# Attention with split-precision products on one core: nine pieces of four tiles per head, even queries first, and a gate by tanh

## The chip, the cores and the metric

The kernel runs on one core of one Trainium2 chip. The metric is the device time of one execution in microseconds. Before the change three runs gave 968.61, 971.37 and 972.35 us (median 971.37). The profiled execution took 972.82 us, and its span, from the first instruction to the last, is 971.1 us.

## The reference

Inputs: x of 4 x 1024 x 128, weights for 16 heads of 64 columns, a projection of 1024 x 128, and a gate layer with an int4-like weight and a rank-16 addition.

```python
xn = layernorm(x)
q, k, v = xn @ Wq + bq, xn @ Wk + bk, xn @ Wv + bv            # per head, 64 columns
scores = (q @ k^T) / 8, masked above the diagonal
att = softmax(scores) / 8
z = att @ v                                                    # (b, h, s, d)
s = z.reshape(b, s, h * d) @ proj                              # a plain reshape, without a transpose
g = silu(xn @ w_int4 + bias + (xn @ a) @ b)
out = x + s * g
```

The reshape takes 16 consecutive queries of one head into one row of 1024. A pair of heads gives 128 rows of the output.

## The kernel before, in words

**Units.** The work is cut into 32 units; a unit is one batch and one pair of heads. The sequence of 1024 is 8 tiles of 128. Everything is computed to nearly fp32 by splitting numbers into a high and a low part.

**Stages of a unit.** `qk`: four fp32 products of 512 columns (three matmuls each, L870 to L872) give K and Q of both heads; ScalarE writes the high half in f16 (KH, QH, L591), VectorE the low half (KL, QL, L769), and SyncE's DMAs lay them out for each head (KA, KB, QA, QB). `max`: per head 12 matmuls (L952) give high-half scores, from which VectorE takes row maxima (L689 with the causal mask, L692 without); `maxT` (L975) transposes them, VectorE writes `neg_max` (L822, L824), and two small DMAs (L456) put it as rows into QB. `score`: keys on partitions, queries on columns, in pieces of up to four tiles; two matmuls per segment (L897, L898) into one of two banks. ScalarE takes exp (L567) into `probs` (4 slots), GpSimd clears what is above the diagonal in masked pieces (L552), ScalarE copies to f16 `p_hi` (L577, 5 slots), GpSimd subtracts to `p_lo` (L501). `pv`: for each tile of queries three products with V1 and V2 (L928), p as the weights, 65 or 64 columns, accumulated in one bank for each half of the queries. `z`: VectorE's reciprocal of the sums (L704) and one multiplication of 128 x 256 (L709). `zT`, `zT_copy`, `proj`: four transposes per half, two ScalarE copies with a stride (L605), and the projection (L987). `gate`: three matmuls, VectorE adds the bias (`g_y`, L854), GpSimd bounds it from below (`g_low`, L514), ScalarE takes exp(-y) (`g_exp`, L634), GpSimd adds 1 (`g_den`, L519), VectorE takes the reciprocal (`g_div`, L859), GpSimd multiplies (`g_silu`, L523). `out`: VectorE (L832), GpSimd's addition of x (L527), a DMA (L463).

**Even and odd queries.** The output's layout wants even and odd queries apart. Before, this is done when p is read as weights: the columns of a pair of tiles are read with a step of two (L921), so that each product has the even or the odd queries of two tiles. If a segment begins at an odd tile, the first 128 columns of the pair are zeros kept in front of each p slot, and the product is made all the same.

**Pieces.** A head has 36 tiles on or below the diagonal, dealt out in ten pieces: six of four tiles and four of three. Half 0 of the queries (tiles 0 to 3) is in pieces 0 to 2, half 1 in pieces 3 to 9.

```python
PIECES = [[(0, 0, 4)], [(1, 1, 3)], [(3, 3, 1), (2, 2, 2)],
          [(0, 4, 4)], [(1, 4, 4)], [(2, 4, 4)], [(3, 4, 4)], [(4, 4, 4)], [(5, 5, 3)], [(7, 7, 1), (6, 6, 2)]]
```

**Order of the work.** Each engine runs its own list, in order. The lists are made from tables of keys: `AT` has for each engine and kind of step one key per number of the step, to which 20 per unit is added (`UNIT = 2 * NPC`); `V_AT` does the same for V, and `ONCE` holds the steps that happen once (the start, the weights of each pair, layer norm of batches 1 to 3). The steps are sorted by key. Keys set only the order on an engine; semaphores set the times. Four banks are dealt out in turn to qk, v, max, maxT, zT, proj and the rest, from the same keys. An engine that comes to a step whose input is missing waits, with all that stands behind it.

Of the kernel before, what the change touches and what calls it, by code (L numbers as in the profile page):

```python
# [8 lines left out]
F16 = mybir.dt.float16  # L9
ALU = mybir.AluOpType  # L10
# [18 lines left out]
PIECES = [[(0, 0, 4)], [(1, 1, 3)], [(3, 3, 1), (2, 2, 2)],  # L29
          [(0, 4, 4)], [(1, 4, 4)], [(2, 4, 4)], [(3, 4, 4)], [(4, 4, 4)], [(5, 5, 3)], [(7, 7, 1), (6, 6, 2)]]  # L30
assert all(s0 % 2 == 0 or n == 0 for piece in PIECES for n, (_, s0, _) in enumerate(piece))
NPC = len(PIECES)
FIRST_OF, LAST_OF = {0: 0, 1: 3}, {0: 2, 1: 9}
# [3 lines left out]
for _i in range(4, T):  # L37
# [8 lines left out]
G_LOW = -87.0  # L46
# [18 lines left out]
        "score": (-0.56, 0.41, 1.1, 2.52, 2.72, 3.67, 6.1, 6.1, 8.91, 10.15, 12.52, 12.62, 12.73, 15.08, 15.13,  # L65
            17.09, 17.16, 17.79, 18.14, 18.85),
        "pv": (5.56, 6.2, 9.42, 9.88, 10.38, 11.8, 12.71, 16.09, 16.1, 16.37, 16.64, 17.54, 17.88, 18.73, 18.95,
            19.76, 20.71, 22.7, 23.06, 23.61),
        "max": (-8.68, -7.99, -7.42, -7.29, -6.09, -6.09, -5.14, -4.59, -4.32, -3.87, -3.83, -3.55, -3.2, -2.74,
            -2.14, -1.63, -1.14, 0.2, 0.55, 1.24, 2.91, 3.58, 5.09, 5.27),  # L70
        "maxT": (-2.69, 6.22),
        "qk": (-18.25, -17.54, -17.54, -13.98),
        "zT": (19, 27.63),
        "proj": (31.04,),
        "gate": (21.31,),
    },
    "act": {
        "score": (-0.21, 0.47, 1.53, 2.09, 3.04, 3.04, 7.12, 8.29, 9.37, 9.54, 12.85, 12.86, 13.16, 14.19, 14.76,
            15.46, 16.91, 17.64, 17.95, 19.43),
        "split": (1.14, 1.65, 2.31, 2.61, 3.34, 5.95, 7.86, 9.95, 11.66, 12.05, 13.9, 13.9, 14.51, 14.59, 14.77,  # L80
            17.43, 18.71, 19.34, 19.44, 20.23),
        "qk": (-18.83, -18.37, -17.55, -14.38),
        "zT_copy": (20.06, 28.84),
        "g_exp": (25.06,),
    },
    "dve": {
        "max": (-10.59, -10.57, -10.31, -10.2, -9.7, -9.7, -8.7, -8.7, -8.42, -8.26, -8.26, -8.21, -8.14, -7.97,
            -6.53, -4.97, -2.82, 0.42, 0.86, 0.96, 1.98, 2.18, 2.83, 3.05),
        "qk_lo": (-18.4, -18.07, -17.79, -15.67),
        "z": (8.45, 12.49, 14.46, 23.53),  # L90
        "neg_max": (-7.83, 5.87),
        "g_y": (21.08,),
        "out": (29.53,),
        "g_div": (26.33,),
    },
    "pool": {
        "score": (1.11, 1.69, 1.99, 3.69, 4.62, 4.94, 4.94, 10.41, 10.68, 11.64, 12.11, 12.32, 12.43, 17.77, 17.77,
            17.77, 17.77, 18.03, 18.03, 19.36),
        "split": (2.29, 2.29, 6.33, 9.68, 9.68, 10.04, 10.52, 11.66, 11.78, 12.14, 12.92, 14.19, 14.19, 14.19, 15.03,
            15.3, 19.03, 19.55, 21.24, 21.49),  # L100
        "g_low": (22.36,),
        "g_den": (30.12,),
        "g_silu": (31.48,),
        "out": (41.86,),
    },
    "sp": {
        "qk": (-44.48, -32.96, -27.76, -27.27),
        "neg_max": (-13.48, -6.21),
        "out": (31.92,),
        "lo": (-31.59, -28.63, -27.24, -19.68),  # L110
# [5 lines left out]
        "v": (6, 8.58),  # L116
    },
    "act": {
        "v1": (4.93, 9.94),
    },  # L120
    "dve": {
        "v2": (4.26, 9.23),
# [18 lines left out]
        (397.68, "xT", 0, 7), (-102.81, "w_scale", 0, 0), (-53.02, "w_scale", 1, 0), (8.45, "w_scale", 2, 0),  # L141
# [916 lines left out]
```

## Time and profile before

| | before |
|---|---|
| runs, median (lowest to highest) | 971.37 us (968.61 to 972.35) |
| profiled execution | 972.82 us, span 971.1 us |
| mean granted clock of TensorE | 0.986 of full |
| busy: PE, POOL, ACT, DVE | 904.3, 869.3, 806.7, 730.8 us |
| DMA | 59.12 MB, mean 61 GB/s |

PE is TensorE's matmuls, PEld its weight loads, DVE VectorE, ACT ScalarE, POOL GpSimd, SP SyncE. "Busy" is the time in which an engine has at least one instruction under way. Matmuls overlap in the array, so the mean length of one is longer than the distance between two, and a busy PE is not PE at its peak.

### The profile page before, as it was taken

Reading aid. Unit: us, or ns where it says so; the run is one execution under the profiler, and the core shown is the slowest. Engines: PE = TensorE matmul, PEld = TensorE weight load, DVE = VectorE, ACT = ScalarE, POOL = GpSimd, SP = SyncE. Lnnn points to the kernel's source line nnn. Section 1 sums busy time; section 2 is a strip of 40 time slices with the busy share of each in tenths; the row PEclk is TensorE's granted clock in tenths of the full one; section 3 lists DMA queues with packets and bytes.
Section 4 is the critical chain, followed back from the end, with each engine's and each line's share of the span. In section 5 each row is a group of like instructions: output and inputs, shape, how many; then the busy total and the mean of one; then the engine's idle time right before and its main releaser. Section 6 shows DMA issues by size and latency. Waiting matters only on the chain.

```text
span 971.1 us, 31963 instructions
## 1 busy us (share of the span) xinstructions
PE 904.3 (93%) x11554; PEld 656.5 (68%) x11554; DVE 730.8 (75%) x2167; ACT 806.7 (83%) x1683; POOL 869.3 (90%) x1205
## 2 busy tenths in 40 slices
PE   3888998999999998999999998999999999999996
PEld 2456765677677676677777765767777777777764
DVE  8887886778777885877877786877788778777761
ACT  2578977799888887988898886889898888888984
POOL 2178999799999999999999899999999999999996
PEclk9999999999999999999999999999999999999998
DMA  4323321332222333122333320333322223333300
GB/s 110 79 59 72 72 45 42 70 70 59 48 49 56 92 70 70 38 50 55 70 71 70 91 52 20 70 70 69 68 59 50 47 60 70 70 70 70 70 6 6
DMA packets 50941, 59.12 MB, mean 61 GB/s; under 512 B 13648, under 2 KB 26208, under 8 KB 50784
## 3 DMA queue, kind: packets, MB, share of 16 engines
q1 hardware_dynamic: 50784, 57.08, 26.2%
q8 instruction: 92, 1.51, 0.7%
q14 instruction: 65, 0.53, 0.2%
HBM read 4.36 MB, written 2.10 MB: 7 GB/s over the span
## 4 chain that ended last, share of the span: by engine, by line
PE 62%; POOL 11%; DVE 8%; issue 6%; DMA 5%; SPq 4%; ACT 3%; POOLq 0%; DVEq 0%; ACTq 0%
PE bank L928 17%; PE bank L952 11%; PE bank L897 9%; PE bank L898 8%; POOL p_lo L501 6%; PE bank L870 4%; DMA QA<-QH 4%; SPq L415 3%; PE bank L987 3%; PE bank L872 3%; PE bank L871 3%; DVE bank L689 3%; POOL xn L533 2%; PE bank L981 2%; POOL probs L552 1%
## 5 line engine op out<-in xcount | busy, mean ns | idle before, releaser
L501 POOL TENSOR_TENSOR p_lo<-probs,p_hi 128x512 f16<-128x512 f32 (+1 forms) x640 | 667.5, 1063 | 23.5 <-ACT p_hi L577 18.8
L567 ACT ACTIVATE probs<-bank 128x512 f32<-128x512 f32 (+1 forms) x640 | 342.8, 554 | 75.8 <-PE bank L898 56.1
L577 ACT ACTIVATE p_hi<-probs 128x512 f16<-128x512 f32 (+1 forms) x640 | 364.9, 591 | 27.3 <-PE bank L928 15.6
L928 PEld LDWEIGHTS bank<-V,p_hi 128*128 128x128 f16 x5120 | 292.0, 99 | 92.0 <-issue 5.8
L928 PE MATMUL bank<-V,p_hi 128*128 128x65 f16 (+1 forms) x5120 | 311.0, 194 | 5.8 <-POOL p_lo L501 5.6
L689 DVE CUSTOM_DVE_ANT_0 bank<-bank,causal 128x128 f32<-128x128 f32 (+3 forms) x512 | 251.5, 496 | 80.3 <-PE bank L952 74.2
L928 PE MATMUL bank<-V,p_lo 128*128 128x65 f16 x2560 | 294.0, 194 | 0.0
L897 PE MATMUL bank<-QA,KA 128*128 128x512 f16 (+3 forms) x768 | 239.8, 329 | 10.5 <-ACT probs L567 8.5
L898 PE MATMUL bank<-QB,KB 67*128 67x512 f16 (+3 forms) x768 | 246.1, 329 | 0.0
L952 PE MATMUL bank<-KA,QA 128*128 128x512 f16 (+3 forms) x768 | 230.2, 329 | 13.1 <-DMA QA<-QH 7.7
L928 PEld LDWEIGHTS bank<-V,p_lo 128*128 128x128 f16 x2560 | 237.1, 98 | 0.0
L692 DVE TENSOR_REDUCE mx_half<-bank 128x1 f32<-128x512 f32 x256 | 175.6, 686 | 15.1 <-PE bank L952 14.0
L552 POOL TENSOR_SCALAR_AFFINE_SELECT probs<-probs 128x128 f32<-128x128 f32 (+1 forms) x384 | 125.0, 330 | 52.8 <-ACT probs L567 50.5
L952 PEld LDWEIGHTS bank<-KA,QA 128*128 128x128 f16 x768 | 73.1, 98 | 67.7 <-DVE mx_half L689 12.0
L897 PEld LDWEIGHTS bank<-QA,KA 128*128 128x128 f16 x768 | 74.3, 98 | 58.6 <-ACT probs L567 27.5
L898 PEld LDWEIGHTS bank<-QB,KB 67*128 67x128 f16 x768 | 75.6, 98 | 19.7 <-issue 0.3
L769 DVE SCALAR_TENSOR_TENSOR KL<-bank,b_all,KH 128x512 f16<-128x512 f32 x64 | 47.9, 750 | 39.6 <-ACT KH L591 39.6
L987 PE MATMUL bank<-pj,zT 128*128 128x128 f32 x512 | 67.1, 286 | 1.3 <-ACT zT L605 1.3
L859 DVE RECIPROCAL g_div<-g_den 128x128 f32<-128x128 f32 x32 | 30.5, 953 | 49.9 <-POOL g_den L519 49.9
L987 PEld LDWEIGHTS bank<-pj,zT 128*128 128x128 f32 x512 | 61.9, 198 | 1.9 <-issue 1.8
L709 DVE TENSOR_TENSOR z<-bank,rden 128x256 f32<-128x256 f32 x128 | 54.3, 425 | 8.9
L870 PE MATMUL bank<-xT_hi,wT_hi 128*128 128x512 f32 x128 | 54.3, 424 | 3.9 <-DVE wT_lo L837 2.2
(120 smaller groups left out, 1069.0 us busy)
## 6 DMA issues: line engine op xcount, KB each, us to landing
QA<-QH SPq DMA_DIRECT2D x128, 128.0 KB, 2.4
KA<-KH SPq DMA_DIRECT2D x64, 128.0 KB, 2.3
KB<-KH SPq DMA_DIRECT2D x64, 128.0 KB, 2.4
KA<-KL SPq DMA_DIRECT2D x64, 128.0 KB, 2.4
QB<-QL SPq DMA_DIRECT2D x64, 128.0 KB, 2.3
out_dram<-out_sb SPq DMA_DIRECT2D x32, 64.0 KB, 2.0
QB<-neg_max SPq DMA_DIRECT2D x126, 2.0 KB
x_sb<-in_L_attn_x_dram SPq DMA_DIRECT2D x3, 512.0 KB, 5.3
```

Of the source, the lines that this page charges most:

```text
L501: inc(pool.tensor_tensor(out=p_lo[:, n % PART_SLOTS, P:P + cols], in0=probs[:, n % SLOTS, 0:cols], in1=p_hi[:, n % PART_SLOTS, P:P + cols] ...
L552: inc(pool.affine_select(out=diag, in_=diag, compare_op=ALU.is_ge, fill=0.0, base=0, pattern=[[0, len(segments)], [1, P]], channel_multipl ...
L567: inc(nc.scalar.activation(probs[:, n % SLOTS, 0:cols], score_ps[n % 2][:, 0:cols], ACT.Exp, scale=1.0 / SCALE), probs_ready)
L577: inc(nc.scalar.activation(p_hi[:, n % PART_SLOTS, P:P + cols], probs[:, n % SLOTS, 0:cols], ACT.Copy), p_hi_ready)
L689: ins = nc.vector.tensor_tensor_reduce(out=ps, in0=ps, in1=causal[:, HALF - keys:HALF], scale=1.0, scalar=LOW, op0=ALU.add, op1=ALU.max, a ...
L692: ins = nc.vector.reduce_max(to, ps, AX.X)
L870: mm(out, w_hi, m_hi, start=True, stop=False, **kw)
L897: mm(dst, KA[:, par, h, keys], QA[:, par, h, queries], start=True, stop=False)
L898: last = mm(dst, KB[0:D + 3, par, h, keys], QB[0:D + 3, par, h, queries], start=False, stop=True)
L928: last = mm(dst if v.shape[-1] == D + 1 else dst[:, 0:D], p, v, start=first, stop=x == len(products) - 1 and (j == i or j == i + 1), skip_ ...
L952: inc(mm(ps[:, 0:keys], QA[:, par, h, i * P:(i + 1) * P], KA[:, par, h, key0:key0 + keys], start=True, stop=True), maxes_ready)
L987: last = mm(ps[:, 0:E], zT[:, c, :, :].rearrange("p h a -> p (h a)"), pj[:, c * E:(c + 1) * E], start=c == 0, stop=c == 7)
```

## The change

The pieces become nine of four tiles; segments may begin at any tile, since every product of p and V now takes one tile alone. `UNIT` becomes 18 by the same formula. `TAKEN`, `FIRST_OF`, `LAST_OF` and `LAST_KEYS` are computed from the pieces. The zero columns in front of p go. Slots are counted over all units, since 18 is no multiple of 4 or 5.

The queries of each tile are now kept evens first: ScalarE's and VectorE's reads of the Q banks have a step of two (VectorE's in two instructions), the causal mask of the maxima and the pattern of GpSimd's mask follow. The means, which come out with evens on partitions 0 to 63 and odds on 64 to 127, are put together by VectorE in four multiplications of 64 partitions in place of one.

The gate is y/2 x (1 + tanh(y/2)): ScalarE's tanh, ScalarE's addition of 1, GpSimd's multiplication; the half is in VectorE's last factor (`v_half`). All keys in `AT`, `V_AT` and `ONCE` are other numbers.

```diff
+PIECES = [[(0, 0, 4)], [(3, 3, 1), (1, 1, 3)], [(2, 2, 2), (0, 4, 2)],
+          [(1, 4, 4)], [(2, 4, 4)], [(3, 4, 4)], [(4, 4, 4)], [(6, 6, 2), (0, 6, 2)], [(7, 7, 1), (5, 5, 3)]]
...
     "pe": {
+        "score": (-0.92, 0.35, 1.44, 1.94, 2.41, 3.03, 4.06, 5.74, 7.31, 9.9, 10.95, 13.5, 13.97, 13.97, 15.37,
+            15.37, 15.51, 15.51),
+        "pv": (5.67, 7.2, 7.91, 8.5, 8.74, 13.35, 13.35, 13.51, 14.34, 15.4, 15.53, 16.14, 16.14, 17.18, 18.73,
+            19.85, 20.68, 20.86),
+        "max": (-10.74, -10.46, -9.62, -9.31, -9.15, -9.15, -7.58, -6.74, -4.58, -4.38, -4.38, -3.97, -3.66, -2.9,
+            -2.88, -1.77, -1.11, 0.76, 1.31, 1.47, 1.8, 2.36, 2.44, 2.69),
+        "maxT": (-2.58, 4.31),
+        "qk": (-20.57, -20.57, -16.53, -16.53),
+        "zT": (18.68, 25.5),
+        "proj": (32.77,),
+        "gate": (24.72,),
...
     "dve": {
+        "max": (-10.6, -10.1, -9.96, -9.41, -9.36, -8.95, -8.44, -5.38, -4.78, -4.63, -4.57, -3.51, -3.08, -2.2,
+            -2.19, -0.05, 0.43, 0.58, 1.35, 1.46, 2.78, 3.24, 3.33, 3.54),
+        "qk_lo": (-19.57, -19.24, -15.18, -14.16),
+        "z": (15.12, 16.07, 17.39, 22.62),
+        "neg_max": (-2.14, 5.63),
+        "g_y": (25.02,),
+        "out": (33.57,),
...
+        def in_tiles(ap):
+            return ap.rearrange("p (t a two) -> p t a two", t=4, two=2)
+        def evens_first(ap):
+            return ap.rearrange("p (t two a) -> p t a two", t=4, two=2)
...
+                    diag = slot[:, 0:on_diagonal, :, :]
-                                           pattern=[[0, len(segments)], [1, P]], channel_multiplier=-1), masked_ready)
+                                           pattern=[[0, on_diagonal], [1, 2], [2, D]], channel_multiplier=-1), masked_ready)
...
-                elif kind == "g_low":
-                    inc(pool.tensor_scalar(g_low[:, :], gate_sb[:, par, :], G_LOW, None, ALU.max), g_low_ready)
-                elif kind == "g_den":
-                    inc(pool.tensor_scalar(g_den[:, :], g_exp[:, :], 1.0, None, ALU.add), g_den_ready)
...
-                    inc(nc.scalar.activation(g_exp[:, :], g_low[:, :], ACT.Exp, scale=-1.0), g_exp_ready)
+                    inc(nc.scalar.activation(g_tanh[:, :], gate_sb[:, par, :], ACT.Tanh, scale=0.5), g_tanh_ready)
+                    wait(act, g_tanh_ready, u, 1)
+                    inc(nc.scalar.activation(g_tanh[:, :], g_tanh[:, :], ACT.Copy, bias=1.0), g_tanh_ready)
...
-                    inc(nc.vector.reciprocal(g_div[:, :], g_den[:, :]), g_div_ready)
...
+                    to, ps = (QH, KH)[which][:, half * HALF:(half + 1) * HALF], turn_bank(turn)[:, :]
+                    if which == 0:
+                        to, ps = evens_first(to).rearrange("p t a two -> p t two a"), in_tiles(ps).rearrange("p t a two -> p t two a")
...
+                    if which == 0:
+                        parts = [(evens_first(to)[:, :, :, odd], in_tiles(ps)[:, :, :, odd], evens_first(hi)[:, :, :, odd])
+                                 for odd in range(2)]
...
-                ins = nc.vector.tensor_tensor(
-                    out=z[:, h, 2 * half:2 * half + 2, :].rearrange("p t (c d) -> p (t c) d", c=2), in0=ps[:, :, 0:D],
-                    in1=rden[:, half, :].unsqueeze(2).to_broadcast([P, 4, D]), op=ALU.mult)
+                for odd in range(2):
+                    rows = slice(odd * D, (odd + 1) * D)
+                    for below in range(2):
+                        ins = nc.vector.tensor_tensor(
+                            out=z[below * D:(below + 1) * D, h, 2 * half:2 * half + 2, odd * D:(odd + 1) * D],
+                            in0=ps[rows, below:4:2, 0:D],
+                            in1=rden[rows, half, below:4:2].unsqueeze(2).to_broadcast([D, 2, D]), op=ALU.mult)
...
+                        v1, v2 = V1[:, u // QUAD % 2, j, head, :], V2[:, u // QUAD % 2, j, head, :]
+                        for t in range(s0, s0 + w):
+                            hi, lo = p_hi[:, (u * 2 * NPC + n) % PART_SLOTS, at:at + P], p_lo[:, (u * 2 * NPC + n) % PART_SLOTS, at:at + P]
+                            dst = z_ps[t // 4][:, t % 4 * (D + 1):(t % 4 + 1) * (D + 1)]
+                            products = [(hi, v1), (hi, v2), (lo, v1)]
```

In the new `ONCE`, ScalarE's `v1` 0 (-32.26) stands ahead of the first `qk` copies (-20.3); before, it stood behind them (-15.67 against -18.83).

## Rows read from the trace of the kernel before

**Rows 1.** The page: busy us of each engine, share of the span, instructions.
```profile
PE 904.3 (93%) x11554; PEld 656.5 (68%) x11554; DVE 730.8 (75%) x2167; ACT 806.7 (83%) x1683; POOL 869.3 (90%) x1205
```
**Rows 2.** Busy by stretch: from:to us, length, each engine's busy us, clock, DMA.
```profile
720.00:820.00 100.00, 99.29 (x1320) 72.68 (x1319) 79.13 (x233) 89.82 (x188) 95.55 (x132) 1.00 0.31 68
```
**Rows 3.** Timeline of the SP queue: issues of the output, one per unit (start us, length).
```profile
723.32 0.58 SPq L463 DMA_DIRECT2D out_dram<-out_sb  x1
...
913.89 0.59 SPq L463 DMA_DIRECT2D out_dram<-out_sb  x1
```
**Rows 4.** Chain that ended last, in order of time (start us, us): PE back to back.
```profile
671.19 0.24 PE bank L871
671.43 0.23 PE bank L872
...
672.00 0.73 PE bank L928 x24
...
673.06 0.36 PE bank L928 x12
673.42 1.87 PE bank L987 x16
...
675.82 0.21 PE bank L897
676.03 0.22 PE bank L898
```
**Rows 5.** Groups of POOL by shape: count, busy us, mean ns, idle before them.
```profile
L501 POOL TENSOR_TENSOR p_lo<-probs,p_hi 128x512 f16<-128x512 f32 x384 | 441.7, 1160 | 20.2 <-ACT p_hi L577 16.0
L501 POOL TENSOR_TENSOR p_lo<-probs,p_hi 128x384 f16<-128x384 f32 x256 | 232.1, 916 | 3.4 <-ACT p_hi L577 2.8
L552 POOL TENSOR_SCALAR_AFFINE_SELECT probs<-probs 128x128 f32<-128x128 f32 x256 | 74.3, 292 | 42.2 <-ACT probs L567 40.8
L533 POOL TENSOR_SCALAR xn<-x_sb,mv 128x128 f32<-128x128 f32 x24 | 18.7, 794 | 0.0
L514 POOL TENSOR_SCALAR g_low<-gate_sb 128x128 f32<-128x128 f32 x32 | 17.0, 530 | 2.7
```
**Rows 6.** Groups of ACT by shape, and its one table load.
```profile
L605 ACT ACTIVATE zT<-bank,bv_col 128x256 f32<-128x256 f32 x128 | 53.2, 472 | 1.4 <-PE bank L981 1.4
L591 ACT ACTIVATE QH<-bank,b_all 128x512 f16<-128x512 f32 x64 | 44.6, 697 | 1.2 <-PE bank L872 1.1
L628 ACT ACT_TABLE_LOAD x1 | 1.3, 1283 | 0.8 <-PEq L1048 0.8
```
**Rows 7.** Groups of DVE by shape.
```profile
L709 DVE TENSOR_TENSOR z<-bank,rden 128x256 f32<-128x256 f32 x128 | 54.3, 425 | 8.9
L854 DVE TENSOR_TENSOR gate_sb<-bank,g_bias 128x128 f32<-128x128 f32 x32 | 9.1, 286 | 3.9 <-PE bank L872 3.9
L769 DVE SCALAR_TENSOR_TENSOR QL<-bank,b_all,QH 128x512 f16<-128x512 f32 x64 | 47.6, 744 | 0.4 <-ACT QH L591 0.3
L859 DVE RECIPROCAL g_div<-g_den 128x128 f32<-128x128 f32 x32 | 30.5, 953 | 49.9 <-POOL g_den L519 49.9
```
**Rows 8.** Table of waits: who waited for whom, total us, times, longest.
```profile
PEld bank L897 <- DMA QB<-neg_max: 3.0, 6, 0.9
PE bank L897 <- DMA QB<-neg_max: 1.7, 3, 0.6
```
**Rows 9.** Timeline around one maxT 0: PE, DVE, the SP queue, PE.
```profile
737.78 0.27 PE L975 MATMUL bank<-ident,mx 128*8 128x128 f32 x1 [0.17 <-DVE mx L697]
738.57 0.28 DVE L824 SCALAR_TENSOR_TENSOR neg_max<-bank,neg_max 8x128 f16<-8x128 f32 x1
738.88 1.40 SPq L456 DMA_DIRECT2D QB<-neg_max  x2
741.52 0.38 PE L897 MATMUL bank<-QA,KA 128*128 128x512 f16 x1
```
**Rows 10.** Timeline of ACT at the start.
```profile
22.98 0.68 ACT L591 ACTIVATE KH<-bank,b_all 128x512 f16<-128x512 f32 x1
26.23 0.60 ACT L582 ACTIVATE V<-bank 128x512 f16<-128x512 f32 x1 [0.29 <-PE bank L872]
```

More of the change, by code:

```diff
@@ L101 @@
[L101 to L104, printed above, removed]
+        "score": (-2.27, -1.03, 0.22, 0.67, 0.9, 3.88, 3.88, 4.05, 4.22, 5.2, 5.42, 6.2, 6.31, 8.75, 11.19, 12.89,
+            13.17, 13.82),
+        "split": (0.79, 1.55, 2.31, 3.44, 3.54, 3.91, 4.2, 4.96, 5.6, 6.37, 7.11, 12.83, 12.83, 12.83, 13.16, 14.89,
+            16.23, 16.72),
+        "g_silu": (23.02,),
+        "out": (38.15,),
     },
     "sp": {
-        "qk": (-44.48, -32.96, -27.76, -27.27),
@@ L108 @@
-        "neg_max": (-13.48, -6.21),
-        "out": (31.92,),
-        "lo": (-31.59, -28.63, -27.24, -19.68),
+        "qk": (-30.71, -26.26, -21.17, -19.27),
+        "neg_max": (-8.77, 1.5),
+        "out": (37.06,),
+        "lo": (-26.2, -25.58, -13.97, -11.5),
     },
@@ L478, in _ @@
             pool.memset(causal[:, :], 0.0).then_inc(s["ident_zero"], 1)
-            pool.wait_ge(s["ident_zero"], 2)
+            pool.memset(causal_odd[:, :], 0.0).then_inc(s["ident_zero"], 1)
+            pool.wait_ge(s["ident_zero"], 3)
             pool.affine_select(out=ident[:, :], in_=ident[:, :], compare_op=ALU.not_equal, fill=1.0, base=0,
                                pattern=[[-1, P]], channel_multiplier=1).then_inc(s["ident_ready"], 1)
-            pool.affine_select(out=causal[:, HALF - P:HALF], in_=causal[:, HALF - P:HALF], compare_op=ALU.is_ge,
-                               fill=LOW, base=0, pattern=[[-1, P]], channel_multiplier=1).then_inc(s["causal_ready"], 1)
+            tile = slice(HALF - P, HALF)
+            for low, first in ((causal[:, tile], 0), (causal_odd[:, :], 1 - P)):
+                pool.affine_select(out=low, in_=low, compare_op=ALU.is_ge, fill=LOW, base=first,
+                                   pattern=[[-1, P]], channel_multiplier=2).then_inc(s["causal_step"], 1)
             for column, power in enumerate((0.5, -0.5)):
@@ L547, in item @@
                     segments = PIECES[n % NPC]
[L548 to L549 removed]
+                    slot = probs[:, (u * 2 * NPC + n) % SLOTS, :].rearrange("p (t two a) -> p t two a", t=4, two=2)
+                    on_diagonal = sum(j == s0 for j, s0, _ in segments)
+                    diag = slot[:, 0:on_diagonal, :, :]
                     wait(pool, probs_ready, u, n + 1)
@@ L902, in item @@
                     h, k = n // NPC, n % NPC
-                    half = int(k >= FIRST_OF[1])
-                    first = k == FIRST_OF[half]
                     if u % QUAD == 0 and h == 0:
                         wait(pe, v2_ready, u // QUAD, max(j for piece in PIECES[:k + 1] for j, _, _ in piece) + 1)
-                    if first:
-                        wait(pe, z_stored, u, h * 2 + half + 1 - 2)
+                    for half in range(2):
+                        if k == FIRST_OF[half]:
+                            wait(pe, z_stored, u, h * 2 + half + 1 - 2)
@@ L911, in item @@
                     wait(pe, p_lo_ready, u, n + 1)
-                    at = P
+                    fresh = {half for half in range(2) if k == FIRST_OF[half]}
+                    head = u % QUAD * 2 + h
+                    at = 0
                     for j, s0, w in PIECES[k]:
-                        at -= s0 % 2 * P
-                        for i in range(s0 - s0 % 2, s0 + w, 2):
-                            for odd in range(2):
-                                c = (i // 2 % 2 * 2 + odd) * (D + 1)
-                                dst = z_ps[half][:, c:c + D + 1]
-                                cols = slice(at + odd, at + 2 * P, 2)
-                                hi, lo = p_hi[:, n % PART_SLOTS, cols], p_lo[:, n % PART_SLOTS, cols]
-                                head = u % QUAD * 2 + h
-                                v1, v2 = V1[:, u // QUAD % 2, j, head, :], V2[:, u // QUAD % 2, j, head, :]
-                                products = [(hi, v1), (hi, v2), (lo, v1)]
-                                for x, (p, v) in enumerate(products):
-                                    last = mm(dst if v.shape[-1] == D + 1 else dst[:, 0:D], p, v, start=first,
-                                              stop=x == len(products) - 1 and (j == i or j == i + 1),
-                                              skip_group_check=True)
-                                    first = False
-                            at += 2 * P
@@ new lines, in item @@
+                        v1, v2 = V1[:, u // QUAD % 2, j, head, :], V2[:, u // QUAD % 2, j, head, :]
[3 more added lines that the diff above has]
+                            products = [(hi, v1), (hi, v2), (lo, v1)]
+                            for x, (p, v) in enumerate(products):
+                                last = mm(dst if v.shape[-1] == D + 1 else dst[:, 0:D], p, v, start=t // 4 in fresh,
+                                          stop=x == len(products) - 1 and j == LAST_KEYS[t], skip_group_check=True)
+                                fresh.discard(t // 4)
+                            at += P
```

144 lines of the change are left out of this document (54 added, 90 removed), and 48 rows, old and new, of the table ONCE.

## The prediction
> **What bounds the kernel now.** I read the page's table of busy time first, then the stretch from 720 to 820 us engine by engine, the output DMAs as a clock of the units (each unit, two heads of one batch, ends in one), the chain that ended last, the groups by shape, and the table of waits. The first two show no single culprit: PE is busy 93% of the span, POOL 90%, ACT 83%, DVE 75%, and from 720 to 820 us PE 99.3, POOL 95.6, ACT 89.8 and DVE 79.1 of 100 us, at full clock [rows 1, 2]. A busy PE is not yet a PE at its rate, so I count its work by the pieces that the chain gives to matmuls back to back. From 723.32 to 913.89 us seven units pass, 27.2 us each [rows 3]. In one unit PE has: 240 products of p and V at 0.030 us (24 in 0.73), 7.2; the scores, 18,432 columns, at 0.217 us per 512, 7.8; the row maxima, half as many columns, 3.9; qk and v, 18 matmuls at 0.234, 4.2; proj, zT, maxT and gate, 29 matmuls at 0.11 to 0.12 (16 in 1.87), 3.3 [rows 4]. That is 26.5 of 27.2 us: in the undisturbed stretch PE is the bound and idles 0.7 us per unit. The span over 32 units is 30.3 us each, so the rest, some 100 us, is start, end, the weights of the first eight units and three places where POOL normalizes a batch, 8 x 0.79 us at a time [rows 5]. Per unit of 27.2 us the others have 26.0 (POOL), 24.4 (ACT) and 21.5 (DVE) by rows 2. POOL is hard behind PE; DVE alone has room, and 1.6 us per unit of it (49.9 over 32) is spent with its queue blocked on the gate's denominator [rows 7].
>
> **The change part by part.**
>
> Products of p and V. Before, an odd tile was computed as one of a pair, so a head had 40 tile products for 36 real ones. The new pieces take tiles singly: 36 x 3 x 64 = 6912 matmuls for 7680. 768 fewer at 0.030 us is 23 us of PE, 0.72 per unit [rows 4]. The weights are now read with step one. 65 columns at 2.4 GHz are 27.1 ns, and 512 columns stand 217 ns apart for 213 of columns, about 3 ns over in either case, so the old step of two cost nothing visible; I take 0, with an end of 1 ns per product (7 us gain) for the range. The scores get 52 matmuls per unit instead of 48, same columns: +0.01 us.
>
> Fewer, fuller pieces. POOL's subtraction: 12 x 1.160 + 8 x 0.916 = 21.25 us per unit becomes 18 x 1.160 = 20.88, -0.37 [rows 5]. ACT makes two exps and two copies fewer for the same columns; the fixed part of one is at most 0.25 (472 and 697 ns for 256 and 512 elements), so -0.7 to -1.0, I take -0.8 [rows 6]. The masks stay 384 and keep their sizes, with one more dimension in the pattern. No row shows that; I take no change, and 20% of 292 ns and more (25 us of POOL, 0.8 per unit) as the bad end.
>
> Gate. POOL loses g_low and g_den, 0.53 each by g_low's row (g_den is the same size): -1.06 per unit [rows 5]. DVE loses a reciprocal of 0.95 [rows 7]. ACT trades an exp for a tanh and a copy of the same 128 elements, 472 less 128 x 0.88 = 0.36 at most: +0.36. One table load of 1283 ns stands in the whole trace [rows 6]. If tanh lives in another set than exp, there are two loads per unit; that is a rival below. DVE's blocked 1.6 us goes.
>
> Queries evens first. ACT's QH read has a step of two in the bank. Its zT copy already reads a bank with a step of eight: (697 - 472) / 256 is 0.88 ns per element, hence no penalty, 0 [rows 6]. DVE's QL becomes two instructions of 256: 744 less 256 x 1.09 (425 and 286 ns for 256 and 128) is 465 each, so +0.19 us for each of two halves, +0.4 per unit [rows 7]. No DVE row has a strided bank read; the low end is 0, the high end a doubled time per element, +1.1 us per unit more. The Trainium skill, "SBUF — State Buffer", the paragraph on cachelines under its table of ports, says that PSUM has 8-byte lines and that non-contiguous patterns there slow matmuls down. Taken to mean reads by other engines too, it would put me at the high end, 35 us of DVE more; the zT row speaks against it on ACT.
>
> Means by DVE. One tensor_tensor of 128x256 at 425 ns becomes four of 64 partitions and 128 elements. The nearest row, a DVE op on 128 elements from a bank, is 286 ns [rows 7], and one on 8 partitions takes 0.28 too [rows 9], so fewer partitions save nothing. 4 x 0.286 - 0.425 = +0.72 us, four times per unit: +2.9, 92 us in all. Ends: 0.25 each if they overlap (+2.3 per unit), 0.425 each (+5.1). The Trainium skill, "VectorE: DVE Perf Modes", section "Two Vector instructions with no wait between them", says that an instruction whose input or output starts in another quadrant than the last one's starts only when all earlier ones have finished. That speaks against the low end; the value I use has no overlap anyway.
>
> Engines after, per unit: PE 25.8, POOL 26.0 - 0.37 - 1.06 = 24.6, ACT 24.4 - 0.8 + 0.36 = 24.0, DVE 21.5 + 2.9 + 0.4 - 0.95 = 23.9. PE stays the bound, but DVE's slack of 5.7 us falls to 2 or 3.
>
> **Waits on the new order.** All queues are rewritten, so I follow the tightest loops with the new keys. (a) maxT 0 to the next unit's first score. Before: maxT at 737.78, DVE's second neg_max at 738.57, SP's two issues from 738.88 for 1.40, the score at 741.52: 3.6 us after maxT, so landing takes at most 1.2 [rows 9]. After: between them PE has qk 0 and 1 (1.4), scores 16 and 17 (0.87), pv 10 to 12 (1.1), two maxima (0.4): 3.8 us. But DVE comes to neg_max over a z (0.16 + 1.15), an out (0.35) and maxima: some 0.2 to 0.4 us later than now. Break-even, up to 0.3 us late. (b) max 23 over maxT 1 to the second head's first score. PE has 7.0 us of work from max 23. DVE needs 1.1 (maximum and merge), QL 0.9, z 1.3, neg_max 0.6, then SP 1.4 and the landing, 1.2 as in (a) to 2.4 (twice that, for a queue of copies ahead of it): 6.5 to 7.7. Late by 0 to 0.7. (c) z of half 1 to the next head's half 1, which now starts two pieces after half 0: DVE needs 2.0 us after maxT 0, PE has 2.6 us of work. Fits. Behind a late score everything on PE waits; stalls of this kind are 4.7 us in total now [rows 8]. I take +0.25 us per unit for the loops and a fuller DVE: +8 us.
>
> **Outside the steady part.** ACT now has the copy of V tile 0 ahead of both KH copies. Before, KH started at 22.98 and V at 26.23 [rows 10]; PE's v 0 follows qk 0, qk 1 and the second w, so KH waits 1 to 2 us longer, and with it the first maxima: +1.5 us. At the three norm places POOL is the bound and brings 1.4 us each, less what PE's saving already counts (0.7): -2 us.
>
> **Sum.** The profiled execution took 972.8 us, 1.7 over its span and 1.4 over the median of 971.4. 972.8 - 23 + 8 + 1.5 - 2 = 957, or 956 against the median.
>
> **The rivals.**
> A. The waits don't grow: the unblocked DVE queue and POOL's 1.4 us pay for the longer z, and idle time shrinks by 0.15 us per unit. 972.8 - 23 - 5 + 1.5 - 2 = 944. For it: POOL was the second bound. Against: DVE's load grows by 2.4 us.
> B. The saving on PE is eaten. Loops (a) and (b) are both late by their middle (0.15 + 0.35) and DVE's lag adds the rest up to 0.7 per unit: 971, give or take 4. For it: two loops without margin. Against: margins as thin were met before with 4.7 us of stalls.
> C. Slower, by one mechanism: DVE's z and strided QL at their upper ends (0.425 each, +1.1), so that DVE has 21.5 + 5.1 + 1.5 - 0.95 = 27.1 us per unit; with the 0.7 us that PE as the bound idles now, 27.8 instead of 27.2: +19 us, 990. It decides once DVE's load is over some 26.5 us per unit, a z instruction of 0.39 us. Against: 286 ns in the nearest row.
> D. Tanh costs table loads: 2 x 1.283 x 32 = 82 us of ACT, which would have 26.6 us per unit and stall the exps' chain twice: near 1000. The Trainium skill, "ScalarE: Activation LUTs", section "Table sets: the hidden batching unit", lists tanh in exp's set, so that one load would do. No run shows it yet.
>
> **How the numbers follow.** Forecast (950 to 964) 0.5, A 0.22, B 0.13, C 0.12, D 0.03. Range: from A less the 7 us of the weights, 937, to C's near side, 976. Within 0.5% (966.5 to 976.2; a measurement of this kernel can hardly tell more from no change) lies B but for its edge: 0.12; slower 0.13; faster 0.75.
>
> **What would show it.** L928's successor with 6912 matmuls, still 24 in 0.73 us; POOL busy 820 to 830 us, without g_low and g_den; one table load; 512 rows of z with 280 to 300 ns each, DVE busy near 800; 128 rows of QL near 465 ns; the output DMAs 26.5 to 26.8 us apart in the late stretch. The sum falls if z takes over 0.39 us, if PE's waits for QB<-neg_max or for DVE's maxima grow past 20 us, or if a second table load appears.

## The result, and the profile after

The changed kernel takes 932.83 us (median of 3 runs, 932.67 to 935.74), before 971.37: a ratio of 0.9602, 95% interval 0.9576 to 0.9628. It is faster by 38.5 us; the spans of the two profiled executions, 971.1 and 930.9 us, differ by 40.2. The forecast was 956, the range 937 to 976, so the sign is right and the time lies below the range, and below rival A's 944 too.

The page of the changed kernel, its busy times (beside [rows 1]):

```profile
span 930.9 us, 30679 instructions
PE 873.6 (94%) x10914; PEld 640.0 (69%) x10914; DVE 802.1 (86%) x2585; ACT 802.3 (86%) x1587; POOL 830.8 (89%) x1077
```

POOL and DVE came nearly as forecast: POOL 830.8 (820 to 830 was said), DVE 802.1 (near 800). ACT fell by 4.4 us, where the terms of the prediction (0.8 less, 0.36 more per unit) make 14. The rows of its exps and copies by themselves fell by 23.5 us in sum, 0.73 per unit and so near the 0.8; busy time, which counts overlapping rows once, fell by less. PE has fallen by 30.7, though the products left out are 23 us of its work, and its time outside "busy" fell as well, from 971.1 - 904.3 = 66.8 to 930.9 - 873.6 = 57.3. Short gaps between matmuls can hide in the busy row, because a matmul's row is longer than the distance to the next: 0.38 us for 512 columns [rows 9], where the next one starts 0.21 to 0.22 later [rows 4]. That the 7.7 us beyond the 23 are such gaps is not shown.

One stretch in the changed kernel, 720 to 820 us (columns as in [rows 2]):

```profile
720.00:820.00 100.00, 99.90 (x1301) 74.36 (x1300) 89.85 (x289) 92.91 (x183) 94.97 (x124) 1.00 0.28 62
```

PE hardly stops; DVE has gone from 79 to 90 us, at the same full clock.

The groups that the prediction named, changed kernel, by shape (as [rows 5 to 7]):

```profile
L715 DVE TENSOR_TENSOR z<-bank,rden 64x128 f32<-64x128 f32 x512 | 147.8, 289 | 14.8 <-DVE rden L706 0.5
L782 DVE SCALAR_TENSOR_TENSOR QL<-bank,b_all,QH 128x256 f16<-128x256 f32 x128 | 55.5, 475 | 0.0
L590 ACT ACTIVATE QH<-bank,b_all 128x512 f16<-128x512 f32 x64 | 41.6, 706 | 2.0 <-PE bank L879 1.8
L505 POOL TENSOR_TENSOR p_lo<-probs,p_hi 128x512 f16<-128x512 f32 x576 | 658.8, 1160 | 10.8 <-ACT p_hi L572 6.2
L547 POOL TENSOR_SCALAR_AFFINE_SELECT probs<-probs 128x128 f32<-128x128 f32 x256 | 75.6, 295 | 48.8 <-ACT probs L562 48.0
L632 ACT ACTIVATE g_tanh<-gate_sb 128x128 f32<-128x128 f32 x32 | 10.3, 321 | 0.0
L626 ACT ACT_TABLE_LOAD x1 | 1.3, 1283 | 0.8 <-PEq L1046 0.8
```

The z instruction takes 289 ns (286 was assumed), QL 475 (465), QH 706 where it was 697 (0 more was assumed), the 128-column mask 295 where it was 292. One table load stands in the whole trace: the Trainium skill, "ScalarE: Activation LUTs", section "Table sets: the hidden batching unit", puts tanh into exp's set, and the trace agrees.

The output DMAs show when each unit ends. Timeline of the SP queue in the changed kernel, the 4th, 9th, 22nd and 29th output (start us, length):

```profile
198.50 0.37 SPq L465 DMA_DIRECT2D out_dram<-out_sb  x1
333.12 0.59 SPq L465 DMA_DIRECT2D out_dram<-out_sb  x1
690.94 0.58 SPq L465 DMA_DIRECT2D out_dram<-out_sb  x1
874.50 0.59 SPq L465 DMA_DIRECT2D out_dram<-out_sb  x1
```

The same outputs in the kernel before, of which the 22nd and 29th stand in [rows 3]:

```profile
208.28 0.59 SPq L463 DMA_DIRECT2D out_dram<-out_sb  x1
349.32 1.48 SPq L463 DMA_DIRECT2D out_dram<-out_sb  x1
```

From the 22nd to the 29th there are 7 units: (874.50 - 690.94) / 7 = 26.2 us each, before 27.2; the prediction had named 26.5 to 26.8 as its sign. From the 4th to the 9th there are 5: 26.9, before 28.2. The table gives every stretch, with two of the experiments that follow (us per unit, each worked out like this from that kernel's own timeline; output 0 is the first):

| outputs | units | before | before with 36 products | ten pieces, old order, all the new work | after |
|---|---|---|---|---|---|
| 0 to 3 | 3 | 32.1 | 32.2 | 32.5 | 29.1 |
| 3 to 8 | 5 | 28.2 | 27.7 | 29.7 | 26.9 |
| 8 to 10 | 2 | 30.4 | 30.1 | 31.2 | 29.5 |
| 10 to 15 | 5 | 27.8 | 27.3 | 29.5 | 26.5 |
| 15 to 17 | 2 | 31.2 | 31.8 | 31.8 | 29.7 |
| 17 to 21 | 4 | 28.0 | 27.8 | 30.2 | 26.8 |
| 21 to 28 | 7 | 27.2 | 26.4 | 28.4 | 26.2 |

How well one trace stands for a kernel can be seen from the run with the gate by tanh below, whose time is that of the kernel before: its four steady stretches have 28.4, 27.9, 28.4 and 27.2. The long late stretch repeats within 0.1, the others within 0.4.

Against PE's work as the prediction estimates it, 26.5 us (before) and 25.8 (after), the 21 units of the four steady stretches had 26 us of waiting before and have 16 now. The prediction read the idle time of a unit, 0.7 us, in the last of these stretches alone; in the others it was 1.2 to 1.7. That is the room in which the gain beyond the products was found. The other seven units gained 13.7 us, 9.0 of them in the first three, and the start and the end together 1.6.

### The profile page after: what moved, and what is told of

It reads as the page before. It is cut to its first block and busy times, and to the rows that moved or that the text cites. A ratio compares the mean times of both kernels' runs of the same rounds, so it can differ in the third digit from the quotient of the medians.

```text
span 930.9 us, 30679 instructions
## 1 busy us (share of the span) xinstructions
PE 873.6 (94%) x10914; PEld 640.0 (69%) x10914; DVE 802.1 (86%) x2585; ACT 802.3 (86%) x1587; POOL 830.8 (89%) x1077
## 3 DMA queue, kind: packets, MB, share of 16 engines
q1 hardware_dynamic: 50784, 57.08, 27.3%
## 5 line engine op out<-in xcount | busy, mean ns | idle before, releaser
L505 POOL TENSOR_TENSOR p_lo<-probs,p_hi 128x512 f16<-128x512 f32 x576 | 658.8, 1160 | 10.8 <-ACT p_hi L572 6.2
L562 ACT ACTIVATE probs<-bank 128x512 f32<-128x512 f32 x576 | 338.6, 600 | 52.3 <-PE bank L905 36.4
L572 ACT ACTIVATE p_hi<-probs 128x512 f16<-128x512 f32 x576 | 356.7, 637 | 9.6 <-POOL probs L547 7.0
L927 PEld LDWEIGHTS bank<-V,p_hi 128*128 128x128 f16 x4608 | 254.0, 98 | 65.8 <-issue 8.1
L927 PE MATMUL bank<-V,p_hi 128*128 128x65 f16 (+1 forms) x4608 | 274.6, 194 | 4.3 <-POOL p_lo L505 2.5
L927 PE MATMUL bank<-V,p_lo 128*128 128x65 f16 x2304 | 259.7, 194 | 0.0
L927 PEld LDWEIGHTS bank<-V,p_lo 128*128 128x128 f16 x2304 | 213.0, 98 | 0.0
L715 DVE TENSOR_TENSOR z<-bank,rden 64x128 f32<-64x128 f32 x512 | 147.8, 289 | 14.8 <-DVE rden L706 0.5
L603 ACT ACTIVATE zT<-bank,bv_col 128x256 f32<-128x256 f32 x128 | 53.7, 471 | 19.8 <-PE bank L979 18.9
L782 DVE SCALAR_TENSOR_TENSOR QL<-bank,b_all,QH 128x256 f16<-128x256 f32 x128 | 55.5, 475 | 0.0
```

The lines of the kernel that those rows point to most:

```text
L505: inc(pool.tensor_tensor(out=p_lo[:, (u * 2 * NPC + n) % PART_SLOTS, 0:cols], in0=probs[:, (u * 2 * NPC + n) % SLOTS, 0:cols], in1=p_hi[:, ...
L562: inc(nc.scalar.activation(probs[:, (u * 2 * NPC + n) % SLOTS, 0:cols], score_ps[n % 2][:, 0:cols], ACT.Exp, scale=1.0 / SCALE), probs_ready)
L572: inc(nc.scalar.activation(p_hi[:, (u * 2 * NPC + n) % PART_SLOTS, 0:cols], probs[:, (u * 2 * NPC + n) % SLOTS, 0:cols], ACT.Copy), p_hi_r ...
L715: ins = nc.vector.tensor_tensor(out=z[below * D:(below + 1) * D, h, 2 * half:2 * half + 2, odd * D:(odd + 1) * D], in0=ps[rows, below:4:2, ...
L927: last = mm(dst if v.shape[-1] == D + 1 else dst[:, 0:D], p, v, start=t // 4 in fresh, stop=x == len(products) - 1 and j == LAST_KEYS[t], ...
```

## The experiments

Each was measured beside runs of the kernel before, whose median lay between 971.7 and 974.3 us; the ratios are taken against these, and a difference under 3 us between two of the experiments is not told apart from that. Where a text expects a number "of the changed kernel", it is the 932.83 us above.

### Parts of the change, put into the kernel before

**Only tanh** (the gate of the changed kernel; pieces, order and everything else as before):

```diff
-        "g_exp": (25.06,),
+        "g_tanh": (25.06,),
```

> The kernel before with the gate by tanh alone: two POOL steps and DVE's reciprocal with its blocked wait go; the order of all else is kept. My prediction gave it nothing by itself (PE the bound): 969 to 972. The coupled theory, after the old gate cost 25 us in the changed kernel: 945 to 955.

970.41 us, ratio 0.9975 (0.9947 to 1.0004): nothing that can be told from no change, and at most 5 us. The 49.9 us for which DVE stood at g_div [rows 7] go, with 1.06 us of POOL and 0.95 of DVE per unit, and no time comes of it in this order.

**Only 36 products** (the ten pieces, those of the tile that a pair has too much left out):

```diff
+                                if odd and i < s0:
+                                    products = []
```

> The kernel before, but of each padded pair of tiles the second product set is left out, so that a head has 36 tile products for 40 (768 matmuls fewer; the output lacks those parts). All else and the order of before. Rigid theory (PE is the bound, my sum): 971.4 - 23 = 948. Coupled theory (PE's time counts half, as when 768 matmuls were added to the changed kernel for 11 us): 958 to 962. If PE idle was not tied to its work at all: 967 or more.

960.63 us, ratio 0.9893 (0.9845 to 0.9941): 11 us for 23 us of work, 6 to 15 by the interval. The two outputs that bound the late stretch in this run's timeline of the SP queue:

```profile
718.96 0.59 SPq L463 DMA_DIRECT2D out_dram<-out_sb  x1
903.96 0.59 SPq L463 DMA_DIRECT2D out_dram<-out_sb  x1
```

(903.96 - 718.96) / 7 = 26.4 us per unit, 0.8 less than before: here the 0.72 us of products count in full. In the stretches before it they bring 0.2 to 0.5, which is hardly more than what these stretches differ by without a change, and at the places where a batch is normalized nothing. In this kernel PE's work counts in full in the last steady stretch alone.

### Parts of the change, taken back or doubled in the changed kernel

**768 products more** (24 per unit repeat a product, so that the means are not the reference's):

```diff
+                            if j == s0 and j % 2 == 1 and t == s0:
+                                for p, v in products:
+                                    mm(dst ..., p, v, start=False, stop=False, ...)
```

> The changed kernel with four tile products per head computed a second time, accumulated once more (768 matmuls more, the count of before; output not the reference's). Theory W with PE as the bound at 0.030 us each: 932.8 + 23 = 956. If the old idle of PE was slack that absorbs work: 940 or less. If products cost more than 0.030 us: over 960.

944.18 us, 0.9726 (0.9682 to 0.977): 11.4 us for 23. Taken away before or added after, the products count for half of their work, with 6 to 16 us of the 23 inside the intervals. The late stretch of this run:

```profile
697.66 1.74 SPq L465 DMA_DIRECT2D out_dram<-out_sb  x1
884.52 0.58 SPq L465 DMA_DIRECT2D out_dram<-out_sb  x1
```

(884.52 - 697.66) / 7 = 26.7 us per unit, 0.5 more than without them, not 0.7: even where PE is busy 99.9 of 100 us, a third of the added work went into idle time.

The two runs also say what all the rest of the change is worth. With the products of before, the changed kernel takes 944.2 us, where the kernel before takes 971.4; with the products of the changed kernel, the kernel before takes 960.6, where the changed one takes 932.8. That is 27 and 28 us for everything that is not the number of products, where the prediction's other terms (8 + 1.5 - 2) make it 7.5 us slower.

**Weights read with a step of two** (the products then take the queries of two tiles, the even ones; the means are not the reference's):

```diff
+                            cols = slice(min(at, 2 * P), min(at, 2 * P) + 2 * P, 2)
```

> The changed kernel with the weights of the products of p and V read with a step of two, as before the change (wrong columns, so the output is not the reference's). My prediction took the step at 0: 932 to 934. If weights of step two load more slowly: 940 or more.

933.98 us, 0.9604 (0.9571 to 0.9636). The step costs nothing, as predicted.

**One z of 128 x 256** in place of four (even and odd queries then stay where the products put them, which is not the layout of the reference):

> The changed kernel with one multiplication of 128x256 for each set of means instead of four (evens and odds are not put together; the output is not the reference's). DVE loses 92 us of work and each chain through z 0.72 us. If the new order hides z: 925 to 932. If DVE's fullness costs time: 905 to 920.

918.10 us, 0.9457 (0.9424 to 0.949). The four z, 2.9 us of DVE per unit or 92 in all, cost 14.7 us in this order.

**The old gate back** (bounding, exp, adding 1, reciprocal; g_low at key 22.1, g_den 23.03, g_div 30.0, g_silu 25.9):

> The changed kernel with the old gate put back: g_low, g_den on POOL (1.06 us per unit), the exp in the place of tanh, the reciprocal of 0.95 us on DVE between two maxima. Theory G: 945 to 950, with DVE's wait for g_den back at 30 us or more. Theory O or W: 933 to 937, since PE is the bound. A POOL-bound kernel would give the full 1.06 x 32 = 34 us: 967.

957.94 us, 0.9862 (0.983 to 0.9895), 25 us more, between the cases of the expectation: the gate that was worth nothing in the kernel before is worth 25 us in this one, at the places that its five steps were given here. The table of waits of this run shows (engine, line, waited for: us, times, longest):

```profile
DVE g_div L887 <- POOL g_den L532: 29.7, 27, 7.2
```

Its cost was then taken apart in three runs. **Two POOL instructions more**, of 128 x 128 at the keys of g_low and g_den, and g_silu as late as there:

> The changed kernel with two more POOL steps of 128x128 per unit (0.53 us each) at the places where the old gate had them, waiting for nothing, and the gate's product as late as with the old gate. The old gate cost 25 us. If POOL's own time is what it costs: 950 to 958. If it is DVE's reciprocal and its blocked wait: 933 to 937. Half and half: 940 to 947.

939.25 us, 0.966 (0.9627 to 0.9693): 6.4 us, with 1.06 us of POOL per unit (34 in all). **One reciprocal more on DVE**, at g_div's place, that waits for nothing:

> The changed kernel with one more reciprocal of 128x128 (0.95 us) on DVE per unit, where the old gate's stood, waiting for nothing. The old gate cost 25 us and its two POOL steps 6.5. If DVE's time is the rest: 948 to 952. If it is the blocked wait for POOL that costs: 936 to 941. Taking 2.9 us per unit off DVE (one z) gave 14.7, so 0.95 by that slope would cost 5: 938.

936.73 us, 0.963 (0.9598 to 0.9661): 4 us, hardly clear of none. **The old gate without the long wait** (from the 957.94 us kernel):

```diff
-        "g_div": (30.0,),
+        "g_div": (31.45,),
-        "g_silu": (25.9,),
+        "g_silu": (26.9,),
```

> The changed kernel with the gate of before, as in the run of 957.94 us, but with g_div asked for later on DVE (its key 31.45 instead of 30.0) and the silu product on GpSimd later still (26.9 instead of 25.9), so that g_den is there when DVE comes to g_div. Of that run's 25 us the two GpSimd operations alone explain 6.4 and the time of one reciprocal on DVE 4. If the remaining 15 us are DVE standing still for g_den (29.7 us of rows there), the row goes and the time is 943 to 947. If they are work and its place in the order, and not the wait, the time is 955 to 960. A wait that only moves to whatever reads the gate gives the same 955 or more, with a new row on the output copy or TensorE.

955.91 us, 0.983 (0.9801 to 0.986). The group of g_div in this run, with the idle time before it at the end:

```profile
L887 DVE RECIPROCAL g_div<-g_den 128x128 f32<-128x128 f32 x32 | 30.2, 943 | 9.9 <-POOL g_den L532 9.9
```

20 of the 29.7 us of standing still are gone and 2 us of time came of it. But PE's waits for DVE's z have grown. In the run of 957.94 us, and then in this one (L948 is the products, L1000 the transposes):

```profile
PEld bank L948 <- DVE z L732: 13.6, 28, 1.4
PE bank L1000 <- DVE z L732: 8.7, 22, 1.7
...
PEld bank L948 <- DVE z L732: 21.5, 33, 1.4
PE bank L1000 <- DVE z L732: 8.8, 23, 1.6
```

With the products' own row (2.4 and 4.5) they are 24.7 and 34.8 us, 9.9 in the changed kernel. So the later reciprocal may cost at its new place, closer ahead of a z, what the shorter wait gave back; the wait on DVE is not cleared as a cause, and the third case of the expectation, a wait that moves on to TensorE, is not excluded. Work by itself accounts for some 10 of the 25 us. The other 15 appear only with all parts of the old gate together, and what makes them stays open: the wait, the chain of five steps over three engines, or places that do not fit them. No order made for the old gate in this kernel was measured.

### Pieces and order

**All the new work in ten pieces and the old order** (the changed code with the old `PIECES`, `AT`, `V_AT` and `ONCE`, tanh at g_exp's key):

> New layout (evens first, 36 tile products, four z instructions) and the tanh gate, but the ten old pieces in the old order of all queues; only the tanh step stands where the exp of the gate stood. The kernel before takes 971.4, the changed one 932.8, of which 23 us are PE's 768 products by my sum; 15.5 us are the open part. Theory O (the new order with its nine pieces brings the open part): 948 to 952. Theory G (the removed gate steps, with DVE's blocked queue, bring it): 932 to 938. Theory W (it is all work on PE, more per product than I took): 932 to 936 too, since the work is gone here as well.

1018.38 us, 1.0483 (1.0443 to 1.0523), 66 us above all that was expected. **The same with one z** (means not in the reference's layout):

> The run with ten pieces in the old order (1018.4), with one multiplication of 128x256 for the means instead of four (output not the reference's). Theory Z (in the old order PE waited for the longer z, 82 us in its rows): 935 to 950. If the old order is slow with the new work for another reason (single-tile products, QL in two parts): 990 or more.

961.64 us, 0.9911 (0.9874 to 0.9948), between the two cases of the expectation. So in the old order the four z cost 57 us, in the new one 14.7. With one z on both sides, nine pieces with their order are worth 961.64 - 918.10 = 43.5 us. The path from before to after is then 971.4 -> 961.6 (products, tanh, strided queries) -> 1018.4 (four z) -> 932.8 (nine pieces and their order). It is one of several paths, and its steps are worth something else in another sequence.

The table of waits of the 1018.38 us run:

```profile
PEld bank L1160 <- DVE z L948: 33.4, 32, 1.8
PE bank L1212 <- DVE z L948: 30.4, 55, 1.6
PE bank L1160 <- DVE z L948: 18.0, 30, 0.9
```

PE stands twice per unit for DVE's z: at the first product into a bank that z still reads (L1160) and at the transposes (L1212). **The transposes asked for later** (from this kernel):

```diff
-        'zT': (19, 27.63),
+        'zT': (20.1, 28.9),
```

> All the new work in ten pieces and the old order (1018.4 us), with the two transposes of z asked for later on TensorE (keys 20.1 and 28.9 instead of 19 and 27.63). There they wait 30.4 us in all for z from DVE. If the old order loses time at this wait, and it is one of the places where four z in ten pieces cost their 57 us, the row shrinks and the time is 990 to 1003. If the loop is held elsewhere and the wait only moves to the next reader, the copy of zT on ScalarE and then the output, the time is 1013 to 1023.

995.33 us, 1.0239 (1.0203 to 1.0274), 23 us less by two keys. Its table of waits:

```profile
PEld bank L1160 <- DVE z L948: 33.2, 32, 2.1
PE bank L1212 <- DVE z L948: 5.1, 5, 1.6
ACT zT L836 <- PE bank L1212: 12.3, 30, 4.5
PE bank L1160 <- DVE z L948: 17.5, 30, 0.9
```

The 30.4 us at the transposes are 5.1 now, and 23 us of time came of it, as the first case of the expectation had it: this wait stood on the path. Not all of it is gone. At the same transposes PE now waits longer for DVE's V, 20.3 us where it was 6.5:

```profile
PEld bank L1212 <- DVE V L1021: 14.9, 22, 1.0
PE bank L1212 <- DVE V L1021: 5.4, 22, 0.6
```

ScalarE waits 12.3 us for the transposes instead of 4.7, and that cost nothing to speak of. The wait of the products for z is untouched. In parts of a unit the old keys 19 and 27.63 of 20 are 0.95 and 1.38, this run's are 1.01 and 1.45, and the changed kernel's 18.68 and 25.5 of 18 are 1.04 and 1.42: its order asks for both sets of transposes later than the old one. Its own table of waits has these rows for the scores:

```profile
PEld bank L904 <- ACT probs L562: 16.0, 18, 3.9
PE bank L904 <- ACT probs L562: 11.0, 8, 3.8
PEld bank L904 <- DMA QB<-neg_max: 8.1, 15, 1.6
```

and these for z, at the transposes (L979) and at the products (L927), small beside the 30.4, 33.4 and 18.0 above:

```profile
PE bank L979 <- DVE z L715: 4.2, 6, 1.6
PEld bank L927 <- DVE z L715: 3.9, 6, 1.4
PE bank L927 <- DVE z L715: 1.8, 2, 0.9
```

Against this the kernel before, in its own table:

```profile
PEld bank L897 <- ACT probs L567: 27.5, 76, 3.6
PEld bank L975 <- DVE mx_half L689: 15.8, 30, 0.6
```

**Nine pieces with the old order** (its keys carried over from ten pieces to nine by interpolation):

> The changed kernel, with nine pieces, but all queues in the old order: the keys of before times 0.9, and those of scores, splits and products interpolated from ten pieces to nine by tiles done; on POOL masks are kept ahead of their own split. Theory O: 945 to 955. Theory G or W: 932 to 937. If the nine pieces themselves matter (POOL's and ACT's fixed parts), it lies below the run with ten old pieces by 3 to 10 us.

1114.20 us, 1.1457 (1.1408 to 1.1506). **Ten pieces with the new order, all the new work**, and **the kernel before in the new order**, keys interpolated the other way:

> All of the changed kernel's work, with the ten old pieces, in the new order: the new keys times 10/9, those of scores, splits and products interpolated from nine pieces to ten by tiles done. Against the run with ten pieces in the old order (1018.4) only the order differs, against the changed kernel (932.8) only the pieces. If the order hides z: 940 to 960. If the nine pieces are what brings it: 1000 or more.

> The kernel before, with all its old work, in the new order made for ten pieces (the gate's steps where the changed kernel with the old gate has them). Only the keys differ from before. If the order is better for any work: 940 to 960. If it only fits the new work: 970 or more. The interpolation may itself cost a few us.

1030.32 us, 1.0592 (1.0555 to 1.0628), and 1044.25 us, 1.0747 (1.0704 to 1.0791). These three are inconclusive on what was asked. An interpolated order is a bad one for either number of pieces, so nine pieces were never seen in an order of the old kind that fits them, and pieces and order are not separated by any run here.

How exact an order has to be is shown by two more. **QL behind neg_max 1 on DVE**, meant to take away the waits for QB<-neg_max:

```diff
-        "qk_lo": (-19.57, -19.24, -15.18, -14.16),
+        "qk_lo": (-19.57, -19.24, -15.18, -12.3),
```

> The changed kernel with one key moved: DVE's second Q low part (0.95 us) stands behind the second head's neg_max instead of ahead of it. PE waited 11.1 us for QB<-neg_max, the loop (b) of the prediction. If that loop is late by DVE's work ahead: 927 to 931, and the wait falls under 5 us. If it is late by SP and the landing: 933.

931.65 us, 0.9572 (0.9544 to 0.9599), 1.2 us below the changed kernel, with overlapping intervals. The waits for QB<-neg_max fell only from 11.1 to 8.3 us, where under 5 was expected, and the weight loads of the products wait 8.4 us for z instead of 3.9. **And the last z behind neg_max 1 too**, one place further:

```diff
-        "z": (15.12, 16.07, 17.39, 22.62),
+        "z": (15.12, 16.07, 17.39, 23.65),
```

> The same, and also the last z behind that neg_max. Loop (b) has 2.2 us of margin then, but zT 1 comes 1.3 us closer to its z. If zT has slack: 925 to 930. If not, PE waits at zT: 933 to 940.

956.62 us, 0.9827 (0.9799 to 0.9855), 25 us more than without this edit, where at most 8 more was expected. The table of waits of this run:

```profile
DVE neg_max L833 <- PE bank L973: 26.9, 32, 3.1
PEld bank L950 <- DVE QL L782: 20.0, 26, 0.9
PE bank L950 <- DVE QL L782: 16.3, 25, 0.7
```

DVE comes to neg_max before PE has made the maxima's transposes, stands there once per unit, and z and QL stand behind it; PE then waits for QL. No amount of work was changed. **maxT 0 one piece of products later in the kernel before**, which takes away its wait for DVE's maxima:

```diff
-        "maxT": (-2.69, 6.22),
+        "maxT": (-2.4, 6.22),
```

> The kernel before with one key moved: PE's first maxT stands behind one product piece (0.36 us) instead of ahead of it. In the rows of before PE waits there 15.8 us, 0.5 per unit, for DVE's last maximum. If such waits on PE are simply lost time: 960 to 965. If the wait is only moved to the next loop (POOL, ACT): 969 to 972.

969.61 us, 0.9963 (0.9941 to 0.9986): about 3 us, 1 to 6 by the interval. The row for mx_half at the maxima's transposes, 15.8 us before, is 0.3. A good part of it has moved to the products, whose row for z was 0.7 us before:

```profile
PEld bank L928 <- DVE z L709: 10.9, 29, 0.7
```

## Why the prediction was off

- **What bounds the kernel.** PE's work of 26.5 us per unit was right (with that work the changed kernel runs the late stretch at 26.7), and that PE is the bound in the undisturbed stretch: there the products counted in full in the kernel before (27.2 to 26.4 in the run with 36 products). The step that failed is the sentence that follows it: the 0.7 us of idle per unit were read from one stretch of seven units, and everything else, "some 100 us", was put down to start, end, weights and norms. Fourteen more steady units idled 1.2 to 1.7 us each. Rival A, which lets idle time shrink by 0.15 us per unit, was priced against the same 0.7 and so came out at 944.
- **Products, -23.** The work is right (6912 matmuls, the step of two costs nothing: 933.98). Its price is not: alone 11 us, in either kernel. The -38.5 hide this miss, because the other terms missed further the other way: together they were said to add 7.5 us and took 27 to 28 off.
- **Waits on the new order, +8.** This is the term with the wrong sign, and with the idle time above it is where the forecast failed. Loops (a) and (b) did get tighter, as said: the wait for QB<-neg_max grew from 4.7 us [rows 8] to 11.1. But they are the only two loops whose change was put into the sum, and those that the new order relaxed were not looked for. The prediction counted stalls of 4.7 us in all, while the scores' weight loads waited 27.5 us for ACT's exps (16.0 now; with the matmuls' own rows 36.0 and 27.0), and the maxima's transposes' 15.8 for DVE's mx_half (2.7 now). In the steady units waiting fell by 10 us where 0.25 each, +5, was said, and in the first three by 7. Which of the looser loops gave this is not shown: the rows are no prices, and the one that was taken away by itself, 15.8 us long, was worth about 3.
- **Means by DVE, +2.9 us of DVE per unit.** 289 ns each, as taken. Four stand in 1.20 us on the timeline. The Trainium skill, "VectorE: DVE Perf Modes", section "Two Vector instructions with no wait between them", has an instruction whose input or output starts in another quadrant (of 32 partitions) than the last one's start only after the earlier ones have finished. Of z's four each but the first changes its start between partitions 0 and 64. The trace agrees, for these do not overlap, while a maximum behind the output's instruction, both from partition 0, starts 0.09 us before that one's end:

```profile
704.51 0.35 DVE L843 SCALAR_TENSOR_TENSOR out_sb<-bank,v_half,gate_sb 128x128 f32<-128x128 f32 x1
704.77 0.42 DVE L691 CUSTOM_DVE_ANT_0 bank<-bank,causal 128x256 f32<-128x256 f32 x1
...
706.42 1.20 DVE L715 TENSOR_TENSOR z<-bank,rden 64x128 f32<-64x128 f32 x4
```

- **Rival C** said that DVE's load decides from 26.5 us per unit. That was too kind: at the 23.9 us of the prediction's count the four z already cost 57 us in the old order. Not only the load counted, but also where in PE's list something waits for z: 23 us came back with the load unchanged.
- **Gate, at nothing by itself.** Right in the kernel before (970.41), wrong in the new one, where it is worth 25 us. By the two runs that add work alone, about 10 of the 25 are the time of POOL and DVE, which have less room than before; the rest stays open.
- **Strided reads of the Q banks.** Nearly right: 475 ns where 465 were taken and 706 where 697 were. The Trainium skill, "SBUF — State Buffer", the paragraph on cachelines, says that non-contiguous access patterns in PSUM slow matmuls down. For VectorE's and ScalarE's reads with a step of two the rows show no more than 10 ns.
- **Start, +1.5.** The copies of KH do stand behind V's first, at 25.85 instead of 22.98, though 1.4 us of this is there before V's copy: ACT's wT_hi ahead of them starts at 24.07 instead of 22.70. But the first output came at 111.23 instead of 112.00. The place in the queue was right, and the time was hidden.
- **Norm places, -2.** The outputs 8 to 10 and 15 to 17 gained 4.7 us, 2.9 of them the products by their work: -1.8, near what was said. The first three units, where the first of the three norms and the weights lie and for which nothing but that norm was costed, gained 9.0, of which 2.2 are the products.
- **Small slips that change nothing.** Rival A's 944 goes with the profiled execution; against the median, as the forecast's 956, it is 943. The score of [rows 9] starts 3.7 us after maxT starts, 3.5 after it ends, where 3.6 is said.

What can be called shown: the products are worth about 11 us and all the rest of the change 27 to 28, the four z cost 14.7 here and 57 there, nine pieces with their order are worth 43.5 without the four z, and asking later for the transposes gave the old order 23 us back. Not shown is how the 43.5 divide between the number of pieces and the order, which of the loosened waits they came from, and why the old gate costs more here than its parts.

## What to carry to other kernels

Read the idle time of the bounding engine per unit in every stretch, not in the cleanest one: the rest is what a new order can give back, and work removed counts in full only where the engine is really the bound (here half of 23 us over the whole, all of it in the late stretch of the kernel before, two thirds in that of the changed one). When every queue is rewritten, follow the loops that get looser as well as those that get tighter, and look for the instruction that waits for the lengthened one: moving the waiting step later was worth 23 us, where 20 us less of a wait on an engine beside it gave 2, with the instruction in another place. The parts of such a change are not additive (the gate 0 or 25 us, the same z 14.7 or 57), so a price found in the old order alone did not hold in the new one.

## What was not expected

One z moved one place down in DVE's list, no work changed, costs 25 us (931.65 to 956.62). A row of 29.7 us of standing still on DVE shrank by 20 for 2 us of time, and a row of 30.4 us on PE shrank by 25 for 23, though in either run another wait of PE grew by 10 to 14. The busy row of PE fell by 30.7 us for 23 us of work.
